# New hand-written orders for all five engines, a full-height bias matmul and shares in one operation

## The chip, the cores and the metric

The kernel runs on the 8 cores of one Trainium2 chip. Each core takes 16 of the 128 samples, that is 512 of the 4096 token rows, and runs the same program; no core waits for another. The metric is the device time of one launch in microseconds (us), on the slowest of the 8 cores.

## The reference, cut to what matters

`x` is 128 samples x 32 channels x 512. Four layers each add `ffn(cond(x))` to `x`.

```python
def cond_0_2_3(x, e):          # layers 0, 2, 3: a mixed 1x1 convolution over the 32 channels
    h = gelu(e @ W0 + b0); h = gelu(h @ W1 + b1)
    att = softmax(h @ W2 + b2)                      # 8 shares for each sample
    agg_w = einsum('bk,koi->boi', att, weight)      # 32 x 32 matrix for each sample
    return einsum('boi,bih->boh', agg_w, x) + (att @ bias_k)[:, :, None]

def cond_1(x, c):              # grouped convolution with 9 taps along the 512, + context
    return conv(x, weight, groups=4, pad=4) + (c @ c_weight.T)[:, :, None] + bias

def ffn_0_1_3(x):              # base matmul + 8 low-rank experts (rank 16), routed for each row
    w = router(x @ W_router.T)                      # top 2 of 8; layer 3: top 8 of 15, mapped
    return x @ W_base.T + b_base + ((x @ A.T) * w) @ B

def ffn_2(x):                  # rms norm, then an int8-rounded gated MLP, 512 -> 1376 -> 512
    q, s = quant(rmsnorm(x)); Wq, ws = quant(W)     # rows of Wg, Wu, Wd scaled to 127 steps
    q2, s2 = quant(silu(q @ Wgq.T * s * wsg) * (q @ Wuq.T * s * wsu))
    return q2 @ Wdq.T * s2 * wsd
```

## The kernel before

Each core holds its 512 rows as four tiles of 128 (t = 0 to 3). Products of layers 0, 1 and 3 are made exact enough by splitting both operands into a rounded high part (type fp32r) and the rest, a low part: three matmuls hi x hi, hi x lo, lo x hi (mm3, lines 311 to 313). Tiles of different layers are interleaved, so while one tile is in layer 0 another is in layer 1.

There is no planner in the kernel: for each of the five engines a list of calls is written out by hand, one call after another, and each engine runs its list in order. A call waits on semaphores for what other engines hand it. So whatever stands behind a waiting call on its engine waits too. The lists are the change's main subject.

SyncE issues the loads: 16 weight pieces (load_piece, 0 to 4 layer 0, 5 the convolution, 6 to 10 layer 1, 11 to 15 layer 3; four slots, so piece n waits until piece n - 4 is split), 15 groups of the gated MLP's weights (load_group; four sets of slots, so group g waits until group g - 4 is transposed), the x tiles, the bias rows (load_row, each sent to all 128 partitions), the mixing kernels, and at the end the stores.

For a weight piece ScalarE makes the high part (split_high) and VectorE or GpSimd the low part (split_low). For a group VectorE takes the largest magnitude of each weight row (largest_weights, L1006) and makes the scale (weight_scales), ScalarE and GpSimd scale and round (scale_weights, scale_weights_rest, L469), TensorE transposes (turn_weights, L1493) and ScalarE keeps the result (keep_weights).

The opening, for all samples of the core: TensorE runs the three small networks, VectorE and ScalarE the softmax (attention_logits_out, attention_exps, attention_shares L1042), TensorE turns the shares (turn_attention, L1546), VectorE copies them out (keep_attention) and makes the first bias (bias_of_first); TensorE spreads them over the partitions (repeat_attention, L1555), VectorE masks them into diagonals (first_diagonal, L1054; GpSimd: diagonal), TensorE mixes the kernels (mix_first, mix, L1564), VectorE makes block diagonals from it (block_diagonals). fill(n) issues n matmuls of 128 columns (L1507) into a bank that nobody reads.

For one tile of layers 0 and 3: cond_turned makes the mixed convolution, transposed, as a bias matmul (L1605: ones x bias_in, 40 rows: 32 for a high part, the last 8 for the low part) followed by 8 passes over x (L1612); input_high and input_low split it; hidden_logits gives expert inputs and router logits (L1672, L1676); router picks and weighs on VectorE with exps on ScalarE; base(l, t, k), k = 0 to 3, is the base matmul (three of 512 columns each); turn_hidden transposes the routed experts' input; hidden_high and hidden_low (hwt_lo, L1191) split it; experts adds the second expert matmul; residual adds to x what add_bias on GpSimd (L497) had prepared. The layer-1 input goes through turn_x, turn_phases, convolve, turn_convolved. In layer 2 cond_rows, norm_weighted, squares, mean_square, root_mean_square, round_input and turn_input give the rounded input; gate, up (L1728), silu, gated (L515), largest, product_scale, round_product, turn_product, down and down_scaled make the MLP, and add_down adds it on GpSimd. gate_scaled(0, 0) also waits for the low parts of all 16 pieces.

hidden_logits(0, 0) is called with free=(rep_ok, 0, 2), that is, it waits for both operations of keep_repeated, which read the bank that it writes.

## Time and profile before

| | |
|---|---|
| median of 3 runs | 154.45 us (154.4 to 154.85) |
| profiled execution, its own time | 155.0 us |
| its slowest core, span | core 1, 153.3 us |
| spans of all cores | 149.3 to 153.3 us |
| TensorE / VectorE / ScalarE / GpSimd busy on core 1 | 94% / 74% / 67% / 47% of the span |
| read from device memory | 18.13 MB |
| fillers | 55 of 128 columns, all in the first 20.2 us |

The profile names engines PE (TensorE), PEld (its weight loads), DVE (VectorE), ACT (ScalarE), POOL (GpSimd) and SP (SyncE); SPq is the issue of a DMA. L12 is line 12 of the kernel. In a timeline a line gives the start and the time in us, engine, line, operation, out<-in, shape, count, and in brackets how long the engine had been idle and for what.

### The profile page before, as it was taken

How to read it: one execution, taken by the hardware profiler on the slowest of the kernel's cores; microseconds unless marked ns; L12 is line 12 of the kernel's file. 1: busy time of each engine (PE TensorE's matmuls, PEld its weight loads, DVE VectorE, ACT ScalarE, POOL GpSimd, SP SyncE). 2: the span in 40 equal slices, each digit the busy share in tenths (PEclk: the TensorE clock that was granted, in tenths of full speed). 3: DMA queues.
4: the chain of work that ended last, by engine and by line, in shares of the span. 5: the costliest groups of instructions: out<-in, count | busy, mean ns of one | idle time of the engine just before them, and what ended most of it. 6: DMA issues, size and time to landing. Idle time of an engine off the chain costs nothing.

```text
span 153.3 us, 3036 instructions; the slowest of 8 cores (149.3 to 153.3 us)
## 1 busy us (share of the span) xinstructions
PE 143.7 (94%) x938; PEld 107.9 (70%) x938; DVE 113.8 (74%) x382; ACT 103.5 (67%) x230; POOL 72.3 (47%) x85
## 2 busy tenths in 40 slices
PE   4949999999999999699999999999999997999992
PEld 1748597988887888587786667556585473767892
DVE  2055838899988993995787899889998987466472
ACT  2579132889999898699898666964494994941310
POOL 5005041947937384811499692148452548333300
PEclk9996559999999999999999999999999999999999
DMA  5898997299996848980481000000000000010103
GB/s 105 188 280 283 222 281 258 57 317 258 294 340 191 238 143 224 314 318 15 85 313 40 2 4 0 2 0 0 4 0 0 0 0 4 0 71 0 73 0 137
DMA packets 11673, 19.39 MB, mean 126 GB/s; under 512 B 1799, under 2 KB 4169, under 8 KB 11657
## 3 DMA queue, kind: packets, MB, share of 16 engines
q1 hardware_dynamic: 11287, 19.02, 41.7%
q10 hardware_dynamic: 370, 0.17, 0.5%
q8 instruction: 8, 0.13, 0.4%
q14 instruction: 8, 0.07, 0.1%
HBM read 18.13 MB, written 1.06 MB: 125 GB/s over the span
## 4 chain that ended last, share of the span: by engine, by line
PE 75%; DMA 10%; DVE 6%; POOL 3%; issue 2%; SPq 2%; DVEq 0%; POOLq 0%
PE G L1728 6%; PE X L1612 6%; DMA bias<-in_bias 5%; PE U L1728 5%; DMA late<-in_wgu 5%; PE YA L311 5%; PE YA L313 4%; PE YA L312 4%; PE HB L1672 4%; PE YB L311 4%; PE YB L313 3%; PE YB L312 3%; PE X L1763 3%; PE HB L1676 3%; PE X L1621 2%
## 5 line engine op out<-in xcount | busy, mean ns | idle before, releaser
L515 POOL TENSOR_TENSOR late<-gu 128x344 f32<-128x344 f32 x16 | 14.6, 925 | 11.2 <-ACT gu L757 7.7
L497 POOL TENSOR_TENSOR x<-x,bias 128x512 f32<-128x512 f32 x12 | 15.3, 1285 | 9.6 <-PE X L1612 7.5
L757 ACT ACTIVATE gu<-gu,s 128x344 f32<-128x344 f32 x16 | 9.1, 580 | 5.0 <-DVE gu L1249 4.7
L1728 PE MATMUL G<-wgu,q_t 128*128 128x344 bf16 x64 | 12.0, 310 | 0.2 <-DVE gu L1249 0.2
L1728 PE MATMUL U<-wgu,q_t 128*128 128x344 bf16 x64 | 12.0, 309 | 0.0
L311 PE MATMUL YA<-w_both,c_hi 128*128 128x512 f32 x24 | 10.9, 454 | 0.0
L469 POOL TENSOR_SCALAR late<-late,winv 128x512 f32<-128x512 f32 (+1 forms) x7 | 4.7, 672 | 12.9 <-DVE winv L1020 12.9
L1612 PEld LDWEIGHTS X<-bd,x 128*128 128x128 f32 x64 | 8.6, 208 | 3.2 <-issue 3.2
L1763 PE MATMUL X<-wd,q_t 128*128 128x512 bf16 (+1 forms) x44 | 10.5, 379 | 0.0
L311 PE MATMUL YB<-w_both,c_hi 128*128 128x512 f32 (+1 forms) x24 | 10.4, 433 | 0.0
L1612 PE MATMUL X<-bd,x 128*128 128x128 f32 x64 | 10.2, 307 | 0.0
L1672 PE MATMUL HB<-w_both,c_hi 128*128 128x272 f32 (+1 forms) x48 | 9.2, 315 | 0.8 <-DVE hwt_lo L1191 0.8
L763 ACT ACTIVATE late<-late,s2inv 128x512 f32<-128x512 f32 (+1 forms) x12 | 7.4, 667 | 3.0 <-DVE s2inv L1273 3.0
L1249 DVE TENSOR_TENSOR gu<-G,wgu_s 128x344 f32<-128x344 f32 x16 | 8.2, 513 | 1.7 <-PE G L1728 1.0
L313 PE MATMUL YA<-w_both,c_lo 128*128 128x512 f32 x24 | 9.5, 394 | 0.0
L312 PE MATMUL YA<-w_both,c_hi 128*128 128x512 f32 x24 | 9.4, 392 | 0.0
L689 ACT ACTIVATE c_hi<-X 128x512 fp32r<-128x512 f32 x8 | 4.7, 591 | 6.9 <-PE X L1612 6.9
L312 PE MATMUL YB<-w_both,c_hi 128*128 128x512 f32 (+1 forms) x24 | 9.0, 375 | 0.0
L313 PE MATMUL YB<-w_both,c_lo 128*128 128x512 f32 (+1 forms) x24 | 9.0, 375 | 0.0
L1672 PEld LDWEIGHTS HB<-w_both,c_hi 128*128 128x128 f32 x48 | 7.7, 200 | 1.9 <-issue 1.3
L1260 DVE TENSOR_REDUCE am<-late 128x1 f32<-128x344 f32 x16 | 8.0, 503 | 1.3 <-POOL late L515 1.3
L1728 PEld LDWEIGHTS G<-wgu,q_t 128*128 128x128 bf16 x64 | 5.5, 98 | 4.9 <-issue 2.2
(273 smaller groups left out, 442.1 us busy)
## 6 DMA issues: line engine op xcount, KB each, us to landing
late<-in_wgu SPq DMA_DIRECT2D x12, 256.0 KB, 4.9
wgu_s<-in_wgu SPq DMA_DIRECT2D x7, 256.0 KB, 5.1
wgu_s<-scales SPq DMA_DIRECT2D x4, 344.0 KB, 5.4
gu<-in_w SPq DMA_DIRECT2D x4, 324.0 KB, 7.1
x<-in_x SPq DMA_DIRECT2D x4, 256.0 KB, 6.6
late<-in_wd SPq DMA_DIRECT2D x4, 256.0 KB, 5.5
bias<-in_bias SPq DMA_DIRECT2D x3, 256.0 KB, 7.2
wgu_s<-in_wd SPq DMA_DIRECT2D x3, 256.0 KB, 6.3
```

Source lines behind the costliest of these rows:

```text
L311: nc.tensor.matmul(out, lh, rh, start=start, stop=False, **kw)
L312: nc.tensor.matmul(out, lh, rl, start=False, stop=False, **kw)
L313: return nc.tensor.matmul(out, ll, rh, start=False, stop=stop, **kw)
L497: g.tensor_tensor(x[:, t, :], x[:, t, :], bias[l][:, :], ALU.add).then_inc(xb_ok[l], 1)
L515: g.tensor_tensor(hh[t % 2][:, c * ICH:(c + 1) * ICH], gu[:, c % 2, 1, :], gu[:, c % 2, 0, :], ALU.mult).then_inc(h_ok, 1)
L757: s.activation(v, v, ACT.Silu, scale=s1[t][:, :]).then_inc(silu_ok, 1)
L1249: v.tensor_tensor(gu[:, c % 2, 0, :], bank["G"][:, 0:ICH], wgu_s[:, c * ICH:(c + 1) * ICH], ALU.mult).then_inc(g_ok, 1)
L1260: v.tensor_reduce(am4[:, t, c:c + 1], hh[t % 2][:, c * ICH:(c + 1) * ICH], axis=AX.X, op=ALU.max, apply_absolute_value=True).then_inc(am_o ...
L1612: last = mm(condbank[l][:, k * P:(k + 1) * P], x[:, t, k * P:(k + 1) * P], bd[l][:, t, :], start=False, stop=(k == KH - 1))
L1672: mm(hb[:, 0:2 * n].rearrange("p (a n) -> p a n", a=2), hi[:, k, :], w_both[l][:, :, k, H:], start=(k == 0), stop=False)
L1728: last = mm(bank[b][:, 0:ICH], q_t[t % 2][:, k, :], wgu[:, k, at:at + ICH], start=(k == 0), stop=(k == KH - 1))
L1763: last = mm(bank["X3"][:, :], q2_t[0:w, c, :], wd[0:w, c, :], start=(c == 0), stop=(c == IK - 1))
```

## The change

Each engine's list of calls gets a new order; apart from fillers no call is added to or taken from the lists but clear_last_bias. A few calls get another semaphore count for the bank they wait for (free=...), as their neighbours changed. The fillers go from 2, 4, 24, 17, 6, 2 to 4, 2, 16, 8, 4. The order was laid out with 240 bytes per ns for the loads. The bias matmul of layer 3 takes 128 rows, of which 88 are cleared by GpSimd; the ones it is multiplied with get 128 rows too. The shares of the attention, which are wanted twice, are written in one operation. The diff, cut to its core:

```diff
-        ones = sb("ones", [BIASK, P], fp32r)
+        ones = sb("ones", [P, P], fp32r)
-        bias_in = {MLPS[m]: sb(f"bias_in{MLPS[m]}", [BIASK, TILES * P], fp32r) for m in TURNED}
+        bias_in = {MLPS[m]: sb(f"bias_in{MLPS[m]}", [P, TILES * P], fp32r) for m in TURNED}
...
+            def clear_last_bias():
+                g.memset(bias_in[3][:, :].bitcast(fp32), 0.0).then_inc(clear_ok, 1)
...
-                for a in range(2):
-                    v.tensor_tensor(shares[:, :, a, 0:EXPERTS], atte[:, :, :],
-                                    attr[:, :, None].broadcast_to((SAMPLES, 3, EXPERTS)), ALU.mult).then_inc(att_dve, 1)
+                v.tensor_tensor(shares[:, :, :, 0:EXPERTS], atte[:, :, None, :].broadcast_to((SAMPLES, 3, 2, EXPERTS)),
+                                attr[:, :, None, None].broadcast_to((SAMPLES, 3, 2, EXPERTS)), ALU.mult).then_inc(att_dve, 1)
...
-                    mm(out, ones[:, 0:P], bias_in[l][:, t * P:(t + 1) * P][:, None, :].broadcast_to((BIASK, KH, P)),
-                       start=True, stop=False)
+                    rows = P if l else BIASK
+                    mm(out, ones[0:rows, 0:P],
+                       bias_in[l][0:rows, t * P:(t + 1) * P][:, None, :].broadcast_to((rows, KH, P)), start=True,
+                       stop=False)
```

The lists, new order only, where the prediction speaks of them (several calls to a line):

```python
# SyncE
load_networks(0), load_networks(1), load_group(0), load_piece(0), load_x(0), load_piece(1),
load_context(), load_piece(2), load_piece(3), load_piece(4), load_group(1), load_row(0), load_x(1),
load_group(2), load_piece(5), load_group(3), load_kernels(), load_piece(6), load_piece(7),
load_group(4), load_x(2), load_piece(8), ...
load_group(12), load_router(), load_group(13), load_map(), load_group(14),
load_row(1), load_row(2), load_row(3), load_piece(12), load_piece(13), load_piece(14),
scales_to_dram(), load_piece(15), scales_to_rows(), store(0) ...
# before: load_piece(3), load_context(), load_group(1), load_piece(4), load_row(0), load_group(2), load_x(1),
#         load_group(3) ... load_router(), load_row(1), load_group(13), load_piece(12), load_group(14),
#         load_row(2), load_row(3) ...

# VectorE, opening
attention_shares(), bias_of_first(), keep_attention(), split_low(0), first_diagonal(0),
largest_weights(0), block_diagonals(0, 0), weight_scales(0), mixed_bias_low(0), split_low(1),
split_low(2), first_diagonal(1), split_low(3), input_low(0, 0), keep_repeated(),
block_diagonals(0, 1), largest_weights(1), router01_pick(0, 0), router01_weigh(0, 0), largest_weights(2) ...
# before: largest_weights(0), attention_shares(), weight_scales(0), keep_attention(), bias_of_first(),
#         split_low(0), first_diagonal(0), first_diagonal(1), split_low(1), block_diagonals(0, 0),
#         keep_repeated(), mixed_bias_low(0), split_low(2), split_low(3), input_low(0, 0) ...

# ScalarE, opening
split_high(0), split_high(1), mixed_bias_high(0), split_high(2), scale_weights(0), split_high(3),
split_high(4), context_out(), input_high(0, 0), logits_low(0, 0), exps(0, 0), hidden_high(0, 0) ...
# before: split_high(3), input_high(0, 0), context_out(), split_high(4) ...

# GpSimd, opening and around bias row 1
constants(), mixed_bias(0), split_low(4), add_bias(0, 0), scale_weights_rest(0..2), diagonal(1) ...
scale_weights_rest(13), add_bias(1, 0), scale_weights_rest(14), split_low(12), root_mean_square(0),
add_bias(1, 1), round_input(0), clear_last_bias(), split_low(13), split_low(14), split_low(15) ...

# TensorE, opening
warm_up(7), network_first(0..2), network_second(0..2), fill(4), attention_logits(0), fill(2),
attention_logits(1), attention_logits(2), fill(16), turn_attention(), repeat_attention(),
mix_first(0), cond_turned(0, 0), context(), turn_weights(0, 0), fill(8), mix_first(1),
hidden_logits(0, 0), cond_turned(0, 1), base(0, 0, 0), base(0, 0, 1), turn_hidden(0, 0),
base(0, 0, 2), base(0, 0, 3), fill(4), turn_weights(0, 1), experts(0, 0), hidden_logits(0, 1),
mix(1), turn_weights(1, 0..1), turn_x(0), base(0, 1, 0) ...
# before: turn_attention, fill(17), turn_weights(0, 0), fill(6), repeat_attention, mix_first(0),
#         cond_turned(0, 0), context, fill(2), turn_weights(0, 1), mix_first(1), hidden_logits(0, 0),
#         base(0, 0, 0..3), turn_hidden(0, 0), cond_turned(0, 1), turn_weights(1, 0..1), experts(0, 0) ...

# TensorE, around cond_rows(0): it was behind base(0, 3, 0) with base(1, 1, 0..3) done
base(0, 3, 0..3), turn_weights(12, 0..2), convolve(2), turn_weights(13, 0), hidden_logits(0, 3),
turn_weights(13, 1..2), turn_scales(), base(1, 1, 0), cond_rows(0), turn_hidden(1, 1), turn_weights(14, 0..2) ...

# TensorE, end
hidden_logits(3, 1), turn_product(0, 2), turn_product(1, 2), base(3, 1, 0), base(3, 1, 1),
down(0, 2), up(3, 3), turn_product(2, 2), down(1, 2), down(2, 2), base(3, 0, 3), turn_hidden(3, 1),
experts(3, 0), base(3, 1, 2), base(3, 1, 3), cond_turned(3, 2), turn_product(0, 3), turn_product(1, 3),
experts(3, 1), hidden_logits(3, 2), turn_product(2, 3), down(0..2, 3), base(3, 2, 0), base(3, 2, 1),
base(3, 2, 2), turn_hidden(3, 2), cond_turned(3, 3), base(3, 2, 3), hidden_logits(3, 3),
experts(3, 2), base(3, 3, 0), base(3, 3, 1), base(3, 3, 2), turn_hidden(3, 3), base(3, 3, 3), experts(3, 3)

# VectorE, end
residual(3, 0), residual(3, 1), router3_pick(2), router3_weigh(2), down_scaled(3), hidden_low(3, 2),
input_low(3, 3), router3_pick(3), router3_weigh(3), residual(3, 2), hidden_low(3, 3), residual(3, 3)
```

## Rows read from the trace of the kernel before

**Rows 1.** Cores: span and mean granted clock of TensorE.
```profile
core 1: 153.3 us, clock 0.965
...
core 6: 149.3 us, clock 1.000
```

**Rows 2.** The page of core 1, busy times.
```profile
PE 143.7 (94%) x938; PEld 107.9 (70%) x938; DVE 113.8 (74%) x382; ACT 103.5 (67%) x230; POOL 72.3 (47%) x85
```

**Rows 3.** Timeline of TensorE, core 1, opening and last matmul.
```profile
11.36 0.22 PE L1546 MATMUL HB<-ident,conv_work 16*40 16x16 f32 x3 [2.04 <-DVE conv_work L1042]
...
13.40 0.66 PE L1555 MATMUL HB<-att_t,q_t 8*128 8x48 f32 x2
...
14.75 1.11 PE L1564 MATMUL YA<-wd 128*128 128x64 f32 x4 [0.32 <-DVE wd L1054]
...
21.98 1.26 PE L1672 MATMUL HB<-w_both,c_hi 128*128 128x272 f32 x4
...
150.17 0.28 PE L313 MATMUL G<-b_hi,hwt_lo 128*128 128x256 f32 x1
```

**Rows 4.** Timeline of TensorE, core 6: hidden_logits(0, 0) and the last matmul.
```profile
18.34 0.80 PE L1672 MATMUL HB<-w_both,c_hi 128*128 128x272 f32 x4
...
146.19 0.28 PE L313 MATMUL G<-b_hi,hwt_lo 128*128 128x256 f32 x1
```

**Rows 5.** Timelines of VectorE and of ScalarE, core 1, opening.
```profile
9.57 1.28 DVE L1006 TENSOR_REDUCE wam<-late 128x1 f32<-128x512 f32 x2 [1.22 <-DMA late<-in_wgu]
...
11.96 1.00 DVE L1080 TENSOR_TENSOR w_both<-gu,w_both 128x648 fp32r<-128x648 f32 x1
...
9.71 0.18 ACT L633 ACTIVATION_READ_ACCUMULATOR HB<-att,attm 16x1 f32 x1
10.38 0.74 ACT L649 ACTIVATE w_both<-gu 128x648 fp32r<-128x648 f32 x1 [0.49 <-DMA gu<-in_w]
```

**Rows 6.** Windows, core 1: length, busy time (count) of PE, PEld, DVE, ACT, POOL.
```profile
core 1: us, PE busy (x) PEld busy (x) DVE busy (x) ACT busy (x) POOL busy (x), PEclk, DMA share, GB/s
10.00:12.50 2.50, 1.14 (x21) 1.14 (x22) 2.28 (x10) 1.67 (x3) 0.91 (x2) 1.00 0.93 285
10.00:22.50 12.50, 10.76 (x62) 8.60 (x63) 7.59 (x22) 5.92 (x10) 3.44 (x3) 0.61 0.94 259
```

**Rows 7.** Waits of TensorE, core 1: us in total, times, longest.
```profile
PE G L1493 <- POOL cw L469: 1.3, 1, 1.3
PE HB L1672 <- DVE hwt_lo L1191: 0.8, 1, 0.8
```

**Rows 8.** Timeline of GpSimd, core 1: add_bias(1, 0) and (1, 1).
```profile
59.82 2.50 POOL L497 TENSOR_TENSOR x<-x,bias 128x512 f32<-128x512 f32 x2 [2.10 <-DMA bias<-in_bias]
```

**Rows 9.** Timeline of SyncE, core 1: issue of piece 4, x(1), bias row 1.
```profile
13.05 0.33 SPq L348 DMA_DIRECT2D gu<-in_b  x1
...
14.84 0.43 SPq L341 DMA_DIRECT2D x<-in_x  x1
...
52.04 0.43 SPq L325 DMA_DIRECT2D bias<-in_bias  x1
```

**Rows 10.** DMA issues, core 1: size, median us to landing.
```profile
gu<-in_b SPq DMA_DIRECT2D x1, 256.0 KB, 5.2
```

**Rows 11.** Timeline of TensorE, core 1: cond_turned(0, 1), experts(0, 0), hidden_logits(0, 1).
```profile
26.50 0.49 PE L1605 MATMUL X<-bias_in,ones 40*128 40x512 f32 x1
26.92 1.16 PE L1612 MATMUL X<-bd,x 128*128 128x128 f32 x8
...
28.65 0.39 PE L312 MATMUL YA<-b_lo,hwt_hi 128*128 128x512 f32 x1
28.88 0.40 PE L313 MATMUL YA<-b_hi,hwt_lo 128*128 128x512 f32 x1
29.11 0.67 PE L1672 MATMUL HB<-w_both,c_hi 128*128 128x272 f32 x4
...
30.01 0.44 PE L311 MATMUL YB<-w_both,c_hi 128*128 128x512 f32 x1
```

**Rows 12.** Timeline of TensorE, core 2: x part of cond_turned(0, 1).
```profile
24.88 2.08 PE L1612 MATMUL X<-bd,x 128*128 128x128 f32 x8 [1.72 <-DMA x<-in_x]
```

More of the change, by code:

```diff
@@ L1413, in _ @@
             up_scaled(0, 2)
+            residual(1, 3)
+            gate_scaled(1, 2)
             largest(3, 1)
+            largest(0, 2)
             product_scale(1)
-            gate_scaled(1, 2)
+            gate_scaled(2, 2)
             up_scaled(1, 2)
@@ L1798, in _ @@
+            turn_weights(0, 1)
+            experts(0, 0)
+            hidden_logits(0, 1, free=(hwt_lo_ok[0], 0))
+            mix(1, free=(c_lo_ok[0], 1))
             turn_weights(1, 0)
             turn_weights(1, 1)
-            experts(0, 0)
-            hidden_logits(0, 1, free=(hwt_lo_ok[0], 0))
+            turn_x(0, free=None)
             base(0, 1, 0)
-            turn_x(0, free=None)
+            base(0, 1, 1)
             turn_weights(2, 0)
             turn_weights(2, 1)
-            mix(1, free=(c_lo_ok[0], 1))
@@ L1807, in _ @@
-            base(0, 1, 1)
+            mix(2, free=(bd_ok, 0, 3))
             base(0, 1, 2)
+            base(0, 1, 3)
             turn_phases(0, free=(xt_ok, 0))
+            turn_hidden(0, 1, free=(rt[0], 1, RT, 2))
             turn_weights(3, 0)
+            cond_turned(0, 2, free=(bd_ok, 0, 4))
+            experts(0, 1)
             turn_weights(3, 1)
-            mix(2, free=(bd_ok, 0, 3))
-            base(0, 1, 3)
-            turn_hidden(0, 1, free=(rt[0], 1, RT, 2))
             turn_weights(4, 0)
@@ L1816, in _ @@
             turn_weights(4, 1)
-            cond_turned(0, 2, free=(bd_ok, 0, 4))
             convolve(0, free=(xp_lo_ok, 0))
+            hidden_logits(0, 2, free=(hwt_lo_ok[0], 1))
             turn_weights(5, 0)
             turn_weights(5, 1)
-            hidden_logits(0, 2, free=(hwt_lo_ok[0], 1))
-            experts(0, 1)
+            turn_x(1, free=(cz_ok, 0))
+            turn_convolved(0, free=(c_lo_ok[0], 2))
+            base(0, 2, 0)
+            base(0, 2, 1)
+            turn_hidden(0, 2, free=(rt[0], 2, RT, 2))
@@ L1835, in _ @@
-            experts(0, 2)
+            convolve(1, free=(xp_lo_ok, 1))
             base(1, 0, 0)
+            turn_hidden(1, 0, free=(rt[1], 0, RT, 2))
             turn_weights(8, 0)
             turn_weights(8, 1)
-            hidden_logits(1, 0, free=(hwt_lo_ok[0], 2))
-            convolve(1, free=(xp_lo_ok, 1))
+            base(1, 0, 1)
+            turn_convolved(1, free=(c_lo_ok[1], 0))
+            base(1, 0, 2)
+            base(1, 0, 3)
+            turn_x(2, free=(cz_ok, 1))
             turn_weights(9, 0)
@@ L1857, in _ @@
             turn_weights(11, 2)
-            base(1, 1, 0)
+            base(0, 3, 0)
+            base(0, 3, 1)
+            base(0, 3, 2)
+            base(0, 3, 3)
+            turn_weights(12, 0)
+            turn_weights(12, 1)
+            turn_weights(12, 2)
+            convolve(2, free=(xp_lo_ok, 2))
+            turn_weights(13, 0)
+            hidden_logits(0, 3, free=(rt[1], 1, RT, 2))
+            turn_weights(13, 1)
+            turn_weights(13, 2)
+            turn_scales(free=(c_lo_ok[0], 3))
+            base(1, 1, 0)
+            cond_rows(0, free=(scales_ok, 0))
+            turn_hidden(1, 1, free=(rt[0], 3, RT, 2))
+            turn_weights(14, 0)
+            turn_weights(14, 1)
+            turn_weights(14, 2)
             base(1, 1, 1)
@@ L1888, in _ @@
             base(1, 2, 1)
+            cond_rows(1, free=(qt_ok, 0))
             turn_phases(3, free=(xt_ok, 3))
-            cond_rows(1, free=(qt_ok, 0))
             gate(0, 0, free=None)
             up(0, 0, free=None)
+            base(1, 2, 2)
+            turn_hidden(1, 2, free=(rt[1], 2, RT, 2))
+            base(1, 2, 3)
             convolve(3, free=(xp_lo_ok, 3))
@@ L1953, in _ @@
+            gate(0, 3, free=(g_ok, 2, NCH, 4))
+            turn_hidden(3, 0, free=(rt[3], 0, RT3, 3))
+            base(3, 0, 2)
+            gate(1, 3, free=(g_ok, 3, NCH, 1))
             up(1, 3, free=(u_ok, 3, NCH, 1))
+            cond_turned(3, 1, free=(c_lo_ok[3], 0))
             gate(2, 3, free=(g_ok, 3, NCH, 2))
             up(2, 3, free=(u_ok, 3, NCH, 2))
-            cond_turned(3, 1, free=(c_lo_ok[3], 0))
             gate(3, 3, free=(g_ok, 3, NCH, 3))
-            up(3, 3, free=(u_ok, 3, NCH, 3))
@@ L1966, in _ @@
             down(1, 2)
             down(2, 2)
-            hidden_logits(3, 1, free=(hwt_lo_ok[3], 0))
+            base(3, 0, 3)
+            turn_hidden(3, 1, free=(rt[3], 1, RT3, 3))
+            experts(3, 0)
+            base(3, 1, 2)
+            base(3, 1, 3)
+            cond_turned(3, 2, free=(c_lo_ok[3], 1))
             turn_product(0, 3, free=(q2t_ok, 2, 4, 4))
-            turn_product(1, 3, free=(q2t_ok, 2, 4, 2))
-            experts(3, 0)
+            turn_product(1, 3, free=(u_ok, 3, NCH, 4))
@@ L1972, in _ @@
+            experts(3, 1)
+            hidden_logits(3, 2, free=(hwt_lo_ok[3], 1))
             turn_product(2, 3, free=(q2t_ok, 3, 4, 1))
```

559 lines of the change are left out of this document (259 added, 300 removed).

## The prediction, made before the changed kernel was run

> **What bounds the kernel now.** I read the cores first, because the time is that of the slowest. Core 1 has the longest span and a low mean clock; core 6 is 4.0 us shorter at full clock [rows 1]. The page of core 1 then says which engine: TensorE is busy 94% of the span [rows 2], so behind the opening the time is the sum of TensorE's work and its few waits. The two cores run almost the same body: from the first matmul of hidden_logits(0, 0) to the last one core 1 takes 150.17 - 21.98 = 128.2 us [rows 3] and core 6 takes 146.19 - 18.34 = 127.9 us [rows 4]. What sets them apart is the opening: core 1 starts that body 3.6 us later.
>
> Why it is late is in the timelines of the opening. On core 1 the exponentials of the attention are done at 9.71 + 0.18 = 9.89 us, but VectorE stands at largest_weights(0), waiting for the first weight group until 9.57, and then reduces for 1.28 us, to 10.85 [rows 5]. The turned attention starts at 11.36, after 2.04 us of idle TensorE [rows 3]. TensorE then runs 17 + 6 fillers and a weight transposition before repeat_attention at 13.40; mix_first(0) follows at 14.75. The windows add the clock: TensorE was busy 1.14 us of the stretch from 10 to 12.5, and over 10 to 22.5 the granted clock was 0.61 of full speed [rows 6], so most of the stretch behind that idling ran at the lower level, 1.2 GHz. Behind the opening, two waits of TensorE stand out: 1.3 us for a weight part that GpSimd scales, and 0.8 us for hwt_lo [rows 7]. The first is not GpSimd's own work: its add_bias(1, 0) had waited 2.10 us for bias row 1 and kept the scaling behind it [rows 8].
>
> **The change, part by part.** The sum is made on core 1 of the profiled execution: last matmul at 150.17, span 153.3, time 155.0 (3.1 us and 1.7 us behind each other, both taken as unchanged). The median of the runs shown, 154.45, is 0.55 lower; I carry that over at the end.
>
> *Opening.* VectorE now does attention_shares, bias_of_first and keep_attention ahead of largest_weights(0). From the end of the reduction to the turned attention it took 0.51 us; with the shares in one operation instead of two I put 0.4, so the turned attention starts at 10.3, and repeat_attention, no longer behind 23 fillers, near 11.0 instead of 13.40. first_diagonal(0) now stands behind split_low(0): ScalarE's high part ends at 10.38 + 0.74 = 11.12, the low part takes 1.00 [rows 5], so mix_first(0) starts near 12.4, 2.35 us earlier. That gain is not kept whole, because hidden_logits(0, 0) waits for keep_repeated, which now stands on VectorE behind input_low(0, 0) and all four low parts. VectorE's work from 10 to 22.5 us was 7.59 us [rows 6], nearly all of it ahead of this point now. With the 0.43 of the reduction that lay before 10 it is 8.0 us from 9.9 on, that is 17.9 without any wait, and 18.9 with a wait for the turned attention and one for the high part. The other bound is ScalarE: split_high(4) now stands ahead of input_high(0, 0). Piece 4 may be loaded when split_low(0) is done, at 12.1 (it was 13.05 [rows 9]); with 5.2 us to landing [rows 10] it is there at 17.4. At the rate of the 648-column copy (0.74) the split and c_hi take 0.6 each; with the context between them c_hi is done at 18.9, c_lo at 19.7, keep_repeated at 20.0. So the body starts between 18.9 and 20.0. I take 19.6, as less is queued ahead of piece 4 than before: -2.4 us on core 1, and about 1 us lost on core 6, which doesn't set the time. Core 1's low clock reached into the body; I give back -0.5 for it.
>
> *Fillers.* 55 become 34. They cost nothing where TensorE waits anyway; the 4 ahead of turn_weights(0, 1) are in the body: +0.2.
>
> *x tile 1.* cond_turned(0, 1) now stands ahead of base(0, 0), which used to cover the landing of x(1). Hidden logits take 30.01 - 29.11 = 0.9 and the bias matmul 0.4 [rows 11], so x is needed at 19.6 + 1.3 = 20.9. SyncE issued it at 14.84 with two weight groups and bias row 0 ahead of it [rows 9]; now one group fewer is ahead, 512 KB, at the 259 GB/s of this stage [rows 6] 2.0 us, and the wait for piece 4 ends 0.9 earlier. Core 2 waited 1.72 us for x(1), until 24.88 [rows 12]; less 2.9 this is 22.0, a wait of 1.1. Core 1 did not wait. Bounds 0 and 4.0 (24.9, as before); I take +1.0.
>
> *Mixing of layer 2.* mix(1) moved up and needs diagonal(1), which GpSimd now does after scaling groups 1 and 2, hence behind VectorE's reductions of both (1.28 us each, rows 5). Bounds 0 and 2; +0.5.
>
> *Bias row 1.* It is issued behind groups 13 and 14 and the map. Behind add_bias(1, 0) stand the scaling of group 14, split_low(12) and the norm; for it waits residual(1, 0), and for that cond_rows(0), which the new order has, added up from the durations of rows 11 and their like, about 46 us into the body. Group 14 may go out when group 10 is turned, some 35 us in, near 56; the row near 58. Landing 7.8 us later as before (52.04 to 59.82 [rows 8, 9]) it is there at 65.8; 1.3 for the sum and 0.7 for the residual make it 67.8. TensorE is there at 65.6 plus the 1.5 added above. So -1.3 for the old wait, +0.5 for the new.
>
> *Bias matmuls of layer 3.* The 40-row one starts at 26.50 and its successor at 26.92: 0.42 us for 512 columns, where full-height ones of the same type start 28.88 - 28.65 = 0.23 apart [rows 11]. With 128 rows I expect 0.23: 4 x 0.19 = 0.8, bounds 0 and 0.8. Clearing the zero rows is one memset on GpSimd, bounded above by its sum of that width (2.50 us for two [rows 8]), at a point where TensorE has other work; without that cover the low part of piece 15 and gate_scaled(0, 0) come late by it. The layer-0 calls stay at 40 rows.
>
> The Trainium skill ("TensorE: Matmul & The Clock Gate", Why this matters for your kernels) says that a single matmul of few rows takes as long as one of 128. By that rule the edit is worth nothing, and the sum is 0.8 higher. The row speaks against it here.
>
> *Rest of the body.* The same calls in another order. Of the end one chain can be followed: the 0.8 us wait for hwt_lo goes, since hidden_logits(3, 1) moved ahead of the last products. But cond_turned(3, 3) comes only three bases behind the last down (9 x 0.23 = 2.1 us), while down_scaled(3) stands on VectorE behind router3_weigh(2) and its sum on GpSimd takes 1.3; and one base stands between turn_hidden(3, 3) and the last experts, where there were two. -0.8 and +1.0, bounds 0 and 2.
>
> Sum: -2.4 - 0.5 + 0.2 + 1.0 + 0.5 - 1.3 + 0.5 - 0.8 - 0.8 + 1.0 = -2.6. So 152.4 for a profiled execution and 151.9 for the median.
>
> **Rivals.** *Everything fits*: none of the new waits (1.0, 0.5, 0.5, 1.0) appears: 148.9. For it speaks that few waits of TensorE are left in the body [rows 7]; against it, that every margin found above is below a microsecond. *x(1) is late and the kernel slower*: place, cond_turned(0, 1). If x lands at 24.9, the wait is 4.0 instead of 1.0, and behind it the x matmuls take 2.08 us as on core 2 instead of 1.16 [rows 11, 12] and a part of base(0, 0) runs low too, 1.5 in all: 156.4. It decides from a landing near 23.5. *The clock stays low*: with 21 fillers fewer, hidden_logits, cond_turned and four bases (0.9 + 1.4 + 2.8 us at full clock) run mostly at 1.2 GHz: +3.0, 154.9. For it speaks core 1, which idled and then ran low; against it core 6. *Row 1 is 2 us later still*: 153.9. *The opening gains nothing*: piece 4 lands late and the body starts at 22: 154.3. *The bias edit is worth nothing*: 152.7, chance 0.15, inside any of these.
>
> The Trainium skill (same page, Part 1: The HAM clock gate) has the throttled state as the default, which activity releases. By that rule fewer fillers favour the low clock and its 154.9. Core 1's stretch agrees: little work from 10 to 12.5, then the low level.
>
> **How the numbers follow.** Forecast 0.40, everything fits 0.20, x late 0.12, low clock 0.10, row late 0.10, no opening gain 0.08. A measurement of this kernel can tell 0.3%, 0.46 us, from no change, so faster is below 154.0. The first two count as faster, and of row late and no opening gain about half: 0.68. Same 0.13, slower 0.19. The range goes from near the full fit to just beyond the low clock, 149.4 to 155.2; the forecast's own is 150.6 to 153.4.
>
> **What would show it.** The turned attention near 10.3 on cores that had it at 11.4; the first matmul of hidden_logits(0, 0) between 18.9 and 20.0 on every core; the clock and a wait for x from 15 to 25 us; the layer-3 bias matmul 0.23 ahead of its successor; no wait for GpSimd's scaled parts, but perhaps one of cond_rows(0). I am wrong if the openings still differ by 4 us between cores, or if TensorE's waits behind 25 us come to more than 3 us.

## The result and the profile after

The changed kernel takes 156.76 us (median of 6, 156.0 to 157.9), the kernel before on the same chip 154.65 (154.3 to 155.4): ratio 1.015, 95% interval 1.0105 to 1.0196. It is slower by 1.5%, where a faster kernel was forecast, and lies above the range on record (149.4 to 155.2). Every ratio below is taken against the kernel before on the same chip. Slow executions, mostly with one die longer than the other, are left out of it, and where the profiled execution was slow (f3, j1, k1, k2, k4, l2), only the places and sizes of waits are read from its trace.

The profiled execution took 157.9 us. Cores: span and mean granted clock.

```profile
core 0: 156.2 us, clock 0.989
core 1: 150.7 us, clock 1.000
core 2: 150.7 us, clock 0.999
core 3: 155.8 us, clock 0.989
...
core 7: 150.2 us, clock 0.974
```

Core 1, the slowest before with 153.3 us [rows 1], now has 150.7; in this execution cores 0 and 3 set the time. Which core is last changes from one execution to the next: cores 0, 1, 3, 4, 6 and 0 in the six of the changed kernel. The busy line of the page (core 0) still has TensorE at 93% [rows 2]:

```profile
PE 144.8 (93%) x913; PEld 110.0 (70%) x917; DVE 113.3 (73%) x381; ACT 104.1 (67%) x230; POOL 73.4 (47%) x86
```

TensorE's timeline on core 1, opening and last matmul, beside [rows 3]:

```profile
10.91 0.25 PE L1551 MATMUL HB<-ident,conv_work 16*40 16x16 f32 x3 [0.32 <-DVE conv_work L1047]
11.74 0.63 PE L1560 MATMUL HB<-att_t,q_t 8*128 8x48 f32 x2 [0.58 <-DVE att_t L1052]
...
13.06 1.11 PE L1569 MATMUL YA<-wd 128*128 128x64 f32 x4 [0.32 <-DVE wd L1059]
...
16.10 2.08 PE L1619 MATMUL X<-bd,x 128*128 128x128 f32 x8
...
20.63 1.19 PE L1679 MATMUL HB<-w_both,c_hi 128*128 128x272 f32 x4
...
147.61 0.28 PE L313 MATMUL G<-b_hi,hwt_lo 128*128 128x256 f32 x1
```

The last matmul of core 1 is at 147.61; the sum on record puts it at 150.17 - 2.6 = 147.57. The sum was made for a core that no longer sets the time.

What sets it in this execution is seen on core 0. SyncE's timeline, then GpSimd's, VectorE's and TensorE's between 66 and 74 us:

```profile
56.54 2.47 SPq L354 DMA_DIRECT2D late<-in_wd  x2
...
60.00 1.38 SPq L354 DMA_DIRECT2D wgu_s<-in_wd  x3
61.42 0.43 SPq L325 DMA_DIRECT2D bias<-in_bias  x1
```
```profile
69.45 0.28 PE L1517 MATMUL X<-ident,wscale 128*26 128x128 f32 x1 [0.65 <-DVE winv L1026]
70.00 1.27 POOL L500 TENSOR_TENSOR x<-x,bias 128x512 f32<-128x512 f32 x1 [3.14 <-DMA bias<-in_bias]
...
71.30 0.69 DVE L1204 TENSOR_TENSOR x<-YB,x 128x512 f32<-128x512 f32 x1 [1.91 <-POOL x L500]
...
72.14 0.77 PE L311 MATMUL YB<-w_both,c_hi 128*128 128x512 f32 x1 [2.41 <-DVE x L1204]
...
73.56 1.91 PE L1628 MATMUL X<-x,bd 128*128 128x512 f32 x2
```

Bias row 1 goes out at 61.42, behind group 14, and lands 8.6 us later. add_bias(1, 0) waits 3.14 us for it, residual(1, 0) for that, and base(1, 1, 0) 2.41 us for the residual, as it takes the same Y bank. Behind the wait TensorE falls to its lower level. The windows show that (length, then busy time of PE, PEld, DVE, ACT and POOL with counts, granted clock, DMA share, GB/s), first two of core 0, then core 1, whose row was issued at 59.15 and landed in time:

```profile
65.00:80.00 15.00, 11.94 (x66) 8.66 (x65) 8.97 (x43) 10.28 (x27) 5.84 (x6) 0.89 0.76 170
72.50:75.00 2.50, 2.50 (x5) 1.33 (x5) 1.85 (x13) 0.94 (x2) 0.75 (x1) 0.50 0.20 53
```
```profile
65.00:80.00 15.00, 14.84 (x98) 11.57 (x97) 12.58 (x49) 14.26 (x38) 9.76 (x10) 1.00 0.74 217
```

Where the time went is clearest with the trace of each core cut in three: from the start to hidden_logits(0, 0); from there to gate(0, 0) (the first G<-wgu,q_t), the stretch that the loads feed; from there to the last matmul. The first two differ between cores. The third is the same on all eight within 0.15 us, in every kernel: a ruler for edits behind the loads. Means over the eight cores of one profiled execution (in brackets least and most), and the timed ratio to the kernel before:

```
kernel                                opening  to gate(0, 0)      rest    ratio [95%]
before                                19.46    59.7 (59.0-61.1)   68.86   1
changed                               20.04    60.7 (58.5-64.0)   68.46   1.015  [1.011, 1.020]
e1 row 1 ahead of group 13            20.00    60.9 (59.3-62.4)   68.44   1.011  [0.998, 1.025]
e2 11 more fillers                    19.75    61.0 (58.5-63.8)   68.44   1.013  [1.003, 1.022]
e3 both                               19.98    61.6 (59.4-63.8)   68.44   1.021  [1.012, 1.031]
e4 bias matmul of 40 rows             20.17    60.3 (58.0-63.3)   69.33   1.022  [1.016, 1.029]
h1 down_scaled(2) later, x(1) early   20.36    59.6 (58.8-60.7)   69.18   1.006  [1.001, 1.011]
j4 fillers 24 + 17                    19.03    60.8 (58.3-64.1)   68.47   1.015  [1.009, 1.020]
l1 row 1 ahead of group 4             19.48    60.3 (58.2-62.2)   68.44   1.000  [0.996, 1.004]
f1 before + 128-row bias              18.65    60.0 (58.8-61.4)   68.20   0.996  [0.992, 1.001]
k3 f1 + row 1 ahead of group 11       19.59    58.8 (58.1-60.3)   68.19   0.993  [0.989, 0.997]
i1 f1 + layer 0, hidden_low(3, 0)     19.61    59.9 (58.7-61.2)   68.12   0.999  [0.995, 1.003]
```

Between the first two rows lie 0.6 us in the mean opening and 1.0 in the mean stretch, 2.9 in its longest one (64.0 against 61.1), and 0.4 come back in the rest. Only the rest is that exact. Up to the first hidden logits changed, e1, e4 and l1 have the same calls and wait for the same loads, and their mean openings go from 19.48 to 20.17; so have before, f1, k3 and j2, with 18.65 to 19.73. So a difference of 0.6 us between two openings, one execution each, may be chance. On the core that is last it adds up to gate(0, 0) at 84.6 (core 0) against 81.3 (core 1 before), 3.3, less 0.4: the 2.9 us between 157.9 and 155.0.

### The profile page after: what moved, and what is told of

The parts are those of the page before. It is cut to its first block, busy times and chain, and to the rows that moved or that the text cites. A ratio compares the mean times of both kernels' runs of the same rounds, so it can differ in the third digit from the quotient of the medians.

```text
span 156.2 us, 2991 instructions; the slowest of 8 cores (150.2 to 156.2 us)
## 1 busy us (share of the span) xinstructions
PE 144.8 (93%) x913; PEld 110.0 (70%) x917; DVE 113.3 (73%) x381; ACT 104.1 (67%) x230; POOL 73.4 (47%) x86
## 4 chain that ended last, share of the span: by engine, by line
PE 70%; DMA 11%; DVE 4%; SPq 4%; ACT 3%; issue 3%; POOL 2%; DVEq 0%; POOLq 0%; ACTq 0%
PE G L1735 6%; PE U L1735 6%; DMA x<-in_x 6%; DMA bias<-in_bias 5%; PE X L1770 4%; PE YB L311 4%; PE YA L311 4%; PE YA L313 4%; PE YA L312 4%; PE YB L313 3%; PE YB L312 3%; PE X L1619 3%; PE HB L1679 3%; SPq L354 3%; PE X L1628 3%
## 5 line engine op out<-in xcount | busy, mean ns | idle before, releaser
L717 ACT ACTIVATE hwt_hi<-HB 128x128 fp32r<-128x128 f32 x12 | 3.3, 277 | 11.9 <-PE HB L1712 9.3
L1770 PE MATMUL X<-wd,q_t 128*128 128x512 bf16 (+1 forms) x40 | 9.8, 379 | 0.2
L1114 DVE TENSOR_TENSOR c_lo<-X,c_hi 128x512 fp32r<-128x512 f32 x8 | 5.5, 689 | 5.2 <-ACT c_hi L695 5.1
L1735 PEld LDWEIGHTS U<-wgu,q_t 128*128 128x128 bf16 x64 | 6.0, 98 | 4.1 <-issue 1.1
L462 POOL TENSOR_TENSOR w_both<-gu,w_both 128x648 fp32r<-128x648 f32 (+1 forms) x4 | 6.5, 1623 | 4.7 <-ACT w_both L655 4.7
```

The source lines that it names most:

```text
L1735: last = mm(bank[b][:, 0:ICH], q_t[t % 2][:, k, :], wgu[:, k, at:at + ICH], start=(k == 0), stop=(k == KH - 1))
L1770: last = mm(bank["X3"][:, :], q2_t[0:w, c, :], wd[0:w, c, :], start=(c == 0), stop=(c == IK - 1))
```

## The experiments

**e1: bias row 1 where it was.**

```
             load_router()
+            load_row(1)
             load_group(13)
             ...
-            load_row(1)
```

> The changed kernel with one call moved back: bias row 1 is loaded right behind the router row, ahead of groups 13 and 14, as it was before the change. Theory A (the late row is the loss): on cores 0 and 3 the row landed at 70.0 and 69.6 us, GpSimd stood 3.0 us for it and TensorE 3.1 and 2.3 us in turn_scales and base(1, 1, 0), and then ran at a lower clock for some us. With the row there in time the slowest core is one of the others (150.2 to 151.9 us of span in that execution), so the time is 153.0 to 154.0, 3 us below the changed kernel. Rival B (the stall there is the late landing of group 14, behind which SyncE had stood, and the row only shares its delay): turn_scales and base(1, 1, 0) still wait 2 us on the same cores, and the time stays above 156. Rival C (the loss is in the opening, common to all cores): 156 too, with the wait gone and the loss elsewhere.

No base waits over 0.3 us behind the row any more, but the stretch stays (60.9). On four cores TensorE now waits 1.2 to 3.0 us for the first part of group 13, the load behind the row. TensorE's waits on core 4:

```profile
PE U L1498 <- ACT late L661: 3.0, 1, 3.0
```

Theory A is half right: the wait was the row's, but moved two groups ahead the row only hands it on. Its two times, 155.2 and 157.2 us, are above the 153 to 154 of the theory; two executions give no more than that, and their interval takes in 1.

**e2: fillers sized to the gaps.**

```
-            fill(16)
+            fill(19)
             turn_attention(free=None)
+            fill(5)
             repeat_attention(free=(att_dve, 0, 5))
+            fill(3)
             mix_first(0)
```

> The changed kernel with 11 fillers more around the turned attention: 19 in place of 16 ahead of it, 5 behind it, 3 behind repeat_attention, sized to the waits of 0.32, 0.58 and 0.32 us that TensorE had there. Theory (the low clock in the opening comes from TensorE standing idle there): the two 8-row bias matmuls take 1.1 instead of 2.07 us, the x part of cond_turned(0, 0) 1.16 instead of 2.08, and hidden_logits(0, 0) starts near 19.0 instead of 20.64 on the cores that had it so; every span falls by 1 to 1.5 us, and the time by as much, to 155.3 to 155.8, if the slowest core still has its late bias row. Rival (the start of hidden_logits(0, 0) is set by VectorE and the landing of piece 4, as the prediction had it): it stays at 20.4 to 20.6, and the time at 156.8.

On four cores (1, 3, 5 and 6) TensorE has no gap left, and their opening is as slow as before the edit. Window and timeline of core 1:

```profile
8.00:21.00 13.00, 13.00 (x78) 10.46 (x78) 8.19 (x23) 7.61 (x17) 2.84 (x2) 1.00 0.88 208
```
```profile
16.12 2.08 PE L1619 MATMUL X<-bd,x 128*128 128x128 f32 x8
...
20.55 0.80 PE L1679 MATMUL HB<-w_both,c_hi 128*128 128x272 f32 x4
```

So standing idle in these gaps is not what keeps TensorE slow; that theory fell. e3, both edits together, was no better than either (1.021 by three executions):

> The changed kernel with both edits: bias row 1 early, 11 fillers more. If the two causes add up: 152.0 to 152.8, faster than the kernel before. If the openings don't gain from fillers: as the kernel with the early row alone, 153.0 to 154.0. If neither the row nor the clock is the cause: 156 or more.

**e4 and f1: the bias matmul, out of the changed kernel and into the one before.**

```
-                    rows = P if l else BIASK
+                    rows = BIASK
```

> The changed kernel with 40 rows instead of 128 in the four bias matmuls of layer 3 (the cleared rows are not read). If a 40-row matmul between full-height ones costs 0.42 us and a 128-row one 0.23: slower by 0.8 us, ratio to the changed kernel 1.005. If a matmul of few rows costs as long as one of 128: no difference. Starts of the bias matmul and of its successor in the trace decide: 0.42 or 0.23 apart.

> The kernel before with one edit of the change: the four bias matmuls of layer 3 read 128 rows, the rest of them cleared by a memset on GpSimd behind round_input(0). Theory (a 40-row matmul costs itself and also holds its successor's and its own weight load, 0.42 us against 0.23 to 0.35, and 0.1 to 0.2 at its predecessor): 1.0 us less on every core, 154.0 where the kernel before takes 155.0, ratio 0.9935. Rival (a few-row matmul takes as long as a full one): ratio 1.000.

The same call on core 2 of the changed kernel, of e4 and of f1:

```profile
118.00 0.51 PE L1611 MATMUL X<-bias_in,ones 128*128 128x512 f32 x1
118.35 1.15 PE L1619 MATMUL X<-bd,x 128*128 128x128 f32 x8
```
```profile
118.60 0.49 PE L1611 MATMUL X<-bias_in,ones 40*128 40x512 f32 x1
119.03 1.16 PE L1619 MATMUL X<-bd,x 128*128 128x128 f32 x8
```
```profile
118.67 0.51 PE L1612 MATMUL X<-bias_in,ones 128*128 128x512 f32 x1
119.02 1.05 PE L1620 MATMUL X<-bd,x 128*128 128x128 f32 x8
```

0.43 us from start to start with 40 rows; 0.35, 0.35, 0.23 and 0.31 in the four calls with 128 in the changed kernel (in f1 0.35, 0.35, 0.42 and 0.23), and the instruction ahead of it gives way 0.1 to 0.2 us sooner. The third stretch is 0.87 us longer without the edit (69.33 against 68.46) and 0.66 shorter with it alone (68.20 against 68.86). A part of the gain comes back as a wait: TensorE stands 0.7 us for round_product(0, 3) in the changed kernel and 0.3 in e4. The other orders of that stretch cost 69.33 - 68.86 = 0.5. Timed, f1 has 0.9962 [0.9918, 1.0007]: no more than the 0.66 us, and not told from nothing.

**f3: the new loads alone**, SyncE's whole list of the changed kernel in the kernel before.

> The kernel before with the changed order of loads on SyncE alone; all other engines as before. Theory A (the loads' new order is the loss: x(1) and bias row 1 later, later transfers in the stretch from 55 to 70 us): the mean span of the cores rises by 1 us or more, with waits of TensorE between 60 and 72 us, ratio 1.007 or more. Theory B (the calls' new order is the loss, because weight slots come free later and the loads follow them): the mean span changes by under 0.5 us, ratio 0.997 to 1.003; of the changed kernel's waits, that for x tile 1 alone shows.

7% slower (1.0714 [1.0648, 1.078]), more than either theory had. GpSimd of the kernel before does add_bias(1, 0) ahead of the scaling of groups 11 to 14; with the row behind group 14 all of that waits. GpSimd and TensorE, core 1:

```profile
69.82 2.48 POOL L497 TENSOR_TENSOR x<-x,bias 128x512 f32<-128x512 f32 x2 [8.31 <-DMA bias<-in_bias]
...
72.90 0.50 PE L1493 MATMUL G<-ident_b,cw 128*128 128x128 bf16 x3 [7.80 <-POOL cw L469]
```

The two orders belong together: a split of the change into loads and calls makes a wait that neither kernel has, and so says nothing of how the loss divides.

**h1: the two waits that most cores share.** Towards its end the new order has a wait for round_product(0, 3) on every core, 0.7 + 0.2 us (below, core 1 of the changed kernel); and cores 0, 3, 5 and 6 waited 0.8 to 1.35 us for x tile 1.

```profile
132.26 0.40 PE L1760 MATMUL G<-ident_b,late 128*128 128x128 bf16 x4 [0.74 <-ACT late L769]
```
```
             load_piece(4)
+            load_x(1)
             load_group(1)
             load_row(0)
-            load_x(1)
...
-            down_scaled(2)
             largest(2, 3)
             largest(3, 3)
             product_scale(3)
+            down_scaled(2)
```

> The changed kernel with two edits for the two waits that most of its cores share: on VectorE down_scaled(2) behind product_scale(3), for the wait of 0.73 + 0.21 us ahead of turn_product(0, 3); on SyncE x tile 1 ahead of weight group 1 and bias row 0, for the wait of 0.58 us (mean of the cores) in cond_turned(0, 1). Theory: each wait that goes is kept to the end, the mean span falls by 1.3 us, the time from 156.8 to 155.5. Rival: what is moved behind them waits instead (turn_weights(1, 0) for group 1; down(0, 3) or cond_turned(3, 2) for the scaled product), gain under 0.5 us.

In the opening's part the theory holds: no core waits for x, and the stretch is 59.6 at 60.7 at most. At the end the rival does: add_down(2) is now late, and the x part of cond_turned(3, 2), which needs it, waits longer than was saved (rest 69.18 against 68.46). TensorE's waits, core 0:

```profile
PE X L1619 <- POOL x L524: 1.8, 1, 1.8
```

**i1: more of the same in the kernel before.** The edit is shown against f1.

```
             constants()
+            clear_first_bias()
...
-                    rows = P if l else BIASK
+                    rows = P
...
-            product_scale(3)
             hidden_low(3, 0)
+            product_scale(3)
```

> The kernel before with the bias edit in layer 3 and in layer 0 (128 rows in all seven calls that read bias_in; a second memset on GpSimd behind constants()), and hidden_low(3, 0) ahead of product_scale(3) on VectorE, for the wait of 0.79 us for hwt_lo that all eight cores have. Expected from the rows: 1.0 for layer 3, 3 x 0.25 = 0.75 for layer 0, 0.5 to 0.8 for the wait: 2.3 us less on every core, 152.7 where the kernel before takes 155.0, ratio 0.985. If loads and not TensorE's work set the end in the first 70 us, the part of layer 0 comes back as waits: 0.990.

0.9989 where 0.985 was expected. The rest fell by 0.08 against f1, as the wait for hwt_lo (0.8) became one for round_product (0.3 + 0.2); and the three calls of layer 0 lie in the stretch that the loads feed, where 60.0 became 59.9. Work taken from TensorE ahead of gate(0, 0) did not show in the time. It may show in the mean of the cores: over all executions compared that is 149.9 us in i1 and 150.3 in f1, a difference that these runs can't tell from chance.

**j4: the fillers of the kernel before.**

```
-            fill(16)
+            fill(24)
             turn_attention(free=None)
+            fill(17)
             repeat_attention(free=(att_dve, 0, 5))
```

> The changed kernel with the filler counts of the kernel before around the turned attention: 24 ahead of it and 17 behind it in place of 16 and 0. With 11 fillers more and TensorE busy without a gap from 8 to 21 us the x part of cond_turned(0, 0) still took 2.08 us on four cores. Theory A (the number of full-size matmuls in a row raises the clock, whatever the gaps): the two first bias matmuls take 1.1 and the x part 1.16 us on most cores, hidden_logits(0, 0) starts at 18.3 to 19.3 as in the kernel before, and the mean span falls by 1 us. Theory B (the level in the opening is chance or set by something else): x part 2.08 us on half of the cores and hidden_logits(0, 0) near 20.6 there, the mean span as in the changed kernel or up to 1 us above it, because the fillers lie on the path.

Theory A in half: on cores 2, 3, 5 and 7 the x part now takes 1.16 us (on none in the changed kernel), on the others still 2.08. hidden_logits(0, 0) starts at 19.03 in the mean, 1.0 earlier, though 25 fillers more lie on the path. The level is beyond chance: with 16 fillers and none behind the turned attention, or the 19, 5 and 3 of e2 and e3, no core of the seven such kernels in the table runs the x part faster than 2.07 us. The 1.0 us is one execution, and part of it can be the scatter of openings named above. Core 2 (20.64 in the changed kernel):

```profile
13.96 1.16 PE L1619 MATMUL X<-bd,x 128*128 128x128 f32 x8
...
18.18 0.74 PE L1679 MATMUL HB<-w_both,c_hi 128*128 128x272 f32 x4 [0.69 <-DVE bias_own L1067]
```

But the time is as it was (1.0147): x tile 1 is waited for on five cores now, up to 2.3 us, and the stretch took 60.8. Over all executions compared the mean span of the cores is 151.8 us against 152.1 in the changed kernel, so the higher level bought 0.3 at most.

**j1, j3, j2, k2, k1, k4: the rows in places where SyncE stands.** On every core of the changed kernel SyncE stands 4.2 us between 31 and 41 us, ahead of group 7, whose slot comes free later than before (there 2.3 us was the most between 31 and 41 us). Both kernels stand longer still at 19 to 29 us, 4.8 to 7.3 us ahead of group 4 in the changed one and 4.4 to 6.5 ahead of group 5 in the one before. Core 2 of the changed kernel, ahead of group 7:

```profile
33.23 0.38 SPq L348 DMA_DIRECT2D gu<-in_w  x1
37.84 0.33 SPq L354 DMA_DIRECT2D wgu_s<-in_wgu  x1
```

From 20 to 65 us its cores moved 230 to 244 GB/s, those of the kernel before 242 to 263. The theory was that the rows could fill these holes.

```
+            load_row(1)
+            load_router()
+            load_row(2)
             load_group(4)
             ...
+            load_row(3)
             load_group(7)
             ...
-            load_router()
             ...
-            load_row(1)
-            load_row(2)
-            load_row(3)
```

This is j1. j3 has x tile 1 early as in h1 besides. j2 is f1 with the four loads ahead of group 5. k2 has all four ahead of group 7, k1 the same with j4's fillers, k4 k1 with load_x(1) ahead of load_row(0).

> The changed kernel with the row loads moved out of the crowded stretch: bias row 1, the router row and the norm row ahead of weight group 4, bias row 3 ahead of weight group 7; these are places where SyncE stood before a weight slot that was not yet free (19.8 to 26.9 us and 33.6 to 37.8 us) while the transfers ran at 190 and 203 GB/s against 329 at their best. Theory (what the cores wait for between 60 and 72 us is the sum of what has to be moved by then, not the order of its last pieces): 0.8 MB leaves that stretch, 3 us at 260 GB/s, the waits for the residual behind bias row 1 and for group 14 go together, the stretch from hidden_logits(0, 0) to gate(0, 0) falls from 58.5 to 64.0 (mean 60.7) to 58.5 to 59.5 on every core, and the time to 153.5. Rival (the early rows only push the weight groups behind them back, and their waits come earlier): mean of that stretch unchanged within 0.3 us, waits at turn_weights between 28 and 50 us.

> The changed kernel with the rows moved as in the kernel with the rows early, and x tile 1 ahead of weight group 1 and bias row 0. The kernel with x tile 1 early had no wait for it on any core; so 0.3 to 0.6 us less in the mean than with the rows alone, 153.0. If x tile 1 early costs elsewhere what it gives, no difference.

> The kernel before with 128 rows in the four bias matmuls of layer 3 and with the three rows and the router row moved ahead of weight group 5, where SyncE stood from 21.3 to 27.9 us and the transfers fell to 122 GB/s. Theory: as for the changed kernel; the wait of TensorE for GpSimd's scaled part (0.9 us in the mean, 2.65 at most) goes, from hidden_logits(0, 0) to gate(0, 0) 59.0 or less on every core instead of 59.0 to 61.1, and the segments behind it shrink by the 0.7 that the bias edit gave alone: 152.5 to 153.3 where the kernel before takes 154.7. Rival: groups 5 and 6 land later and turn_weights(5, 0) or (6, 0) waits; no gain over the bias edit alone, 154.3.

> The changed kernel with bias row 1, the router row, the norm row and bias row 3 loaded directly ahead of weight group 7, where SyncE stood from 33.8 to 38.0 us. Theory (the transfers that are missing there are missed between 60 and 72 us): the waits behind bias row 1 (2.41 us at most) and for group 14 go, none takes their place at 35 to 39 us, and the stretch from hidden_logits(0, 0) to gate(0, 0) is 58.5 to 60 on every core, mean 59.3 against 60.7; mean span 1.3 us less, 155.0. Rival (the stretch is set by the sum of bytes and the spread of the landing times, wherever the rows go): mean 60.2 or more, as with the rows ahead of group 4 (60.14).

> The changed kernel with the fillers of the kernel before (24 and 17) and the rows ahead of weight group 7. If opening and loads are two causes that add up: hidden_logits(0, 0) at 19.0 in the mean (20.05 in the changed kernel), the stretch behind it 59.3, the rest 68.4, so 149.8 of mean span against 152.1 and 150.6 before the change: about 153.5 us. If the gain of the opening is lost again because the loads don't come earlier, the stretch grows by what the opening gives and the mean stays at 151 or above.

> As the kernel with fillers and rows, and x tile 1 ahead of bias row 0 (behind weight group 1). The wait for x tile 1 was 0.8 us in the mean of the cores with the fillers restored. Expected: it goes to 0.2 or less and the mean span falls by another 0.4 to 0.6 us, 153.0. Rival: bias row 0 lands later and GpSimd's diagonals, queued behind its sum, make mix(1) wait: no gain.

Each time the waits at 60 to 72 us all but went, and others came, for the weight groups right behind the rows: at 34 to 39 us in j1 (up to 3.3 us) and j3 (4.2), at 36 to 40 us on all cores in j2 (1.2 to 6.0), at 47 to 54 us on all cores in k2 (1.2 to 7.5), k1 and k4. Ratios: j1 1.005 [0.999, 1.011], j3 1.016, j2 1.036, k2 1.028 (two executions), k1 1.020, k4 1.021. The rivals hold, but for j1 only in the places of the waits: its time lies between that of the changed kernel and that of the one before. How the wait travels, core 4 of k2, VectorE then TensorE:

```profile
50.46 0.69 DVE L1012 TENSOR_REDUCE wam<-wgu_s 128x1 f32<-128x512 f32 x1 [7.12 <-DMA wd_s<-in_wgu]
...
53.39 0.28 DVE L1196 TENSOR_TENSOR hwt_lo<-HB,hwt_hi 128x128 fp32r<-128x128 f32 x1
```
```profile
53.81 0.76 PE L311 MATMUL YA<-b_hi,hwt_hi 128*128 128x512 f32 x1 [7.53 <-DVE hwt_lo L1196]
```

VectorE stands at the reduction of a weight group that lands late, with hidden_low queued behind it.

**l1, l2, k3: one row of 0.26 MB instead of four loads of 0.8 MB in all.** In l1 bias row 1 alone goes ahead of group 4, in l2 with j4's fillers; k3 is f1 with it ahead of group 11.

```
+            load_row(1)
             load_group(4)
             ...
-            load_row(1)
```

> The changed kernel with bias row 1 alone moved ahead of weight group 4. Theory (0.26 MB fits where the transfers ran at 190 GB/s from 25 to 30 us): no core waits behind bias row 1 or for group 14 at 66 to 73 us, none at 35 to 39 us, the stretch from hidden_logits(0, 0) to gate(0, 0) is 58.5 to 60 us, mean 59.3 against 60.7, and the mean span 151.0 against 152.1: 155.2. Rival (the transfers have no slack anywhere in the new order): waits of 1 us and more at 35 to 50 us on several cores, mean of the stretch 60.2 or more.

> As the kernel with bias row 1 ahead of group 4, and the 24 and 17 fillers of the kernel before. If opening and row are separate causes: hidden_logits(0, 0) 0.5 to 1.0 us earlier in the mean than without the fillers, the stretch behind it as there, mean span 150.3, 154.2, within 0.3% of the kernel before. If an earlier start only meets the same landings: the stretch grows by what the opening gives.

> The kernel before with 128 rows in the bias matmuls of layer 3 and bias row 1 ahead of weight group 11 (issue near 47 instead of 51.5 us). Theory: the wait for GpSimd's scaled part (1.0 us in the mean with the bias edit alone) goes, and the groups behind the row, 1 us later, still land in time: mean span 149.6 against 150.6, 153.7. Rival: weight groups 11 to 14 land 1 us later and TensorE waits for them instead: 150.6, as with the bias edit alone.

l1: no wait over 0.3 us behind the row or for groups 13 and 14 on any core, ratio 1.0002 [0.9961, 1.0044]. One line moved takes back the change's loss. It takes it from the longest stretch (62.2 against 64.0) more than from the mean: that is still 60.3, not the 59.3 of the theory: cores 0 and 5 wait 1.9 and 0.4 us at 34 to 38, and four cores wait 0.9 to 1.6 us for x tile 1, three of which then run at the lower level. Windows of core 3:

```profile
20.00:22.50 2.50, 0.93 (x4) 0.62 (x5) 2.36 (x8) 0.53 (x2) 1.39 (x2) 0.88 0.93 284
22.50:25.00 2.50, 2.50 (x10) 2.26 (x10) 2.11 (x8) 0.00 (x0) 0.55 (x1) 0.50 1.10 328
```

l2 is 1.0094 [1.0045, 1.0143]: with the fillers one core waited 3.3 us for x. k3 has the lowest ratio of all, 0.9932 [0.9893, 0.9972], with the wait for GpSimd's scaled part gone on every core and 58.8 in the stretch; its interval overlaps that of f1, so what the row adds there is seen in the trace and not shown in the time.

## Why the prediction was wrong

*The step that failed* is the first: "The sum is made on core 1", with "about 1 us lost on core 6, which doesn't set the time". The time is the last of eight cores, and another core is last in nearly every execution. For core 1 the total held (147.61 against 147.57), and that was luck, as several terms missed in opposite directions. But six cores started hidden_logits(0, 0) at 18.3 to 20.4 before, and of these five lost 0.7 to 2.4 us where core 1 gained 1.35; and on cores 0 and 3 bias row 1 came late. One of the signs put down for being wrong shows there: behind 25 us TensorE of core 0 waits 0.65 + 2.41 + 0.73 + 0.22 = 4.0 us, more than 3.

*Opening.* -2.4 was -1.35 on core 1 (20.63 instead of 19.6); three cores start at 19.0 to 19.1, within the 18.9 to 20.0 on record, and five at 20.6. The places up to mix_first(0) were off by 0.6 to 0.7 on core 1. The sum took VectorE and piece 4 as the bounds of the rest; but TensorE stands nowhere from mix_first(0) to hidden_logits(0, 0) there, and its own work at the lower level is the bound: the x part took 2.08 us on all cores, not 1.16. Nor did the 0.5 given back for core 1's clock come: its hidden logits took 1.26 us before and 1.19 now. "The clock stays low" had a chance of 0.10. j4 shows that the fillers have a part in it; they were priced at +0.2 for those that stay, and nothing for those that go. But j4 also shows that restoring them doesn't take back the loss in the time.

*x tile 1.* +1.0: 0.8 to 1.35 us on four cores and nothing on four. Right in size where it came.

*Mixing of layer 2.* +0.5: no such wait on any core.

*Bias row 1.* This was the nearest to the cause. Issue near 58 and landing 7.8 us later became 58.9 to 59.7 on six cores, and 61.4 and 61.5 on cores 0 and 3 with landings 8.6 and 8.1 us later, near 70 instead of at 65.8. Two things were missed. The order of calls puts base(1, 1, 0) ahead of cond_rows(0), and base(1, 1, 0) already needs the residual. And a late row is not alone: on core 0 group 14 was late too (0.65), x tile 1 earlier (0.83), and of the 5.5 us by which core 0's stretch exceeds core 1's, 64.0 - 58.5 - 0.83 - 0.65 - 2.41 = 1.6 are left, for which the lower clock behind the wait (72.5 to 75.0 us, 0.50) is the likely cause. The rival priced at 153.9 had the right place, and its price was too small: a row 2 us late, where it was 4, and without the slower matmuls that follow. l1 shows the row's part: with that one load moved, 1.015 becomes 1.000. Why l1 is then no faster than the kernel before, where 0.983 was forecast, stays open in part: its trace has the lower level in the opening on all cores and waits for x tile 1 on four, and no run takes both away at no cost elsewhere.

*Bias matmuls.* -0.8: -0.87 and -0.66 by e4 and f1. The direction was read rightly, and the size held by another split: 0.23 came in one call of four, and the rest of the gain at the instruction ahead. The rule of the Trainium skill ("TensorE: Matmul & The Clock Gate", Why this matters for your kernels) that few rows take as long as 128 would have made it 0; the trace disagrees, 0.43 against 0.23 to 0.35 in the changed kernel.

*Rest.* The 0.8 for hwt_lo went to 0.1 or less, and a wait of 0.9 for round_product(0, 3) came in its place on every core, which was not foreseen; -0.8 and +1.0 together were +0.5 for all orders of the third stretch, instead of +0.2.

*The other rule.* That the throttled state is the default which activity releases ("TensorE: Matmul & The Clock Gate", Part 1, in the Trainium skill) agrees with j4, where 25 fillers more brought the x part to 1.16 us on four cores; e2 speaks against reading it as a matter of gaps alone, as four cores without a gap kept 2.08 us.

## What to carry to other kernels

On eight cores make the sum for the core that will be last, not for the one that was: cut the trace of every core at the point where its loads are all in, and ask of each edit in front of that point what it does to the worst landing. Here the load without a slot to wait for, placed last in a crowded stretch, was the one that got late; moved a long way ahead and alone it cost little (l1, k3), moved two groups (e1), or in company (j and k runs), it passed its wait to the next. In the stretch fed by transfers, TensorE's work saved did not show as time saved; behind it the trace kept 0.66 and 0.87 us of it on every core. And compare openings over several executions: here the mean of one and the same opening moved by up to 1.1 us between two of them.

## What the runs showed of the hardware

The granted clock in a window did not tell the rate by itself: from 8 to 21 us core 1 of e2 shows 1.00 while the x part takes 2.08 us. Core 5 of the changed kernel takes the same in a window of 0.50:

```profile
14.58 2.08 PE L1619 MATMUL X<-bd,x 128*128 128x128 f32 x8
...
15.00:17.50 2.50, 2.50 (x18) 2.50 (x18) 1.92 (x4) 1.43 (x4) 0.50 (x1) 0.50 1.04 171
```

So here the durations of equal matmuls say at which level a stretch ran. After a wait of 1.6 us for x the granted clock fell to 0.50 for the next 2.5 us (l1, core 3), and that core's stretch is 62.2 - 58.2 - 1.6 = 2.4 us longer than the shortest beyond the wait itself. Cores 5 and 6 of the changed kernel waited 1.2 and 1.35 us for x, core 6 another 1.5 behind the row, and did not fall. A 40-row matmul of 512 columns among full-height ones cost 0.43 us, one of 128 rows 0.23 to 0.35 in the changed kernel (one call of f1 0.42), and the 40-row one started 0.1 to 0.2 us later behind its predecessor.
